# Extra products of ones on TensorE between the first scans of the head attention

### What is the reference?

```python
def _encoder_block(x, Wq, bq, Wk, bk, Wv, bv, Wo, bo, rel_bias, W1, b1, W2, b2):
    ...
    qm = q.reshape(d_batch * NB_HEADS, q_len, d_head)
    km = k.reshape(d_batch * NB_HEADS, q_len, d_head)
    vm = v.reshape(d_batch * NB_HEADS, q_len, d_head)
    att = jnp.einsum('nqd,nkd->nqk', qm, km)
    att = jax.nn.softmax(att, axis=-1)
    ...
    att_out = jnp.einsum('nqk,nkd->nqd', att + batch_pos, vm)
    ...

x = x + 0.5 * _L0_ffn_ref(_layernorm(x, axis=-1), ...)
x = x + _L0_attn_ref(_layernorm(x, axis=-1), ...)
x = x + 0.5 * _L0_ffn_ref(_layernorm(x, axis=-1), ...)
```

### Which lines change?

In the opening, before the first score, every second scan from the fifth on is followed by two products of the tile of ones with itself, read four times over (128 rows, 512 columns). They go into `o_ps`, which nothing has written yet, and no engine waits for them. There are 14 such pairs in unit 0 and 12 in unit 1, so 52 products. The wait for the constants now stands behind the fourth scan and not behind the last of unit 0.

```diff
+            def keep_busy(e):
+                if e % 2 == 1:
+                    ones = onesr[:, :].rearrange("p (o c) -> p o c", o=1).broadcast_to([P, 4, P])
+                    for k in range(2):
+                        nc.tensor.matmul(o_ps[:, :], onesr[:, :], ones, start=True, stop=True)
+
             pe.wait_ge(scan_loaded[0], 16 * LOADS)
-            for e in range(SCANS):
+            for e in range(BANKS):
                 scan(0, e)
             pe.wait_ge(constants_set, 4)
+            for e in range(BANKS, SCANS):
+                scan(0, e)
+                keep_busy(e)
             for e in range(LEAD * PAIR):
                 scan(1, e)
+                keep_busy(e)
             for u in range(UNITS):
                 step(u)
```

### What did one profiled run look like?

The page is one execution under the profiler, slowest core; times in us unless marked ns, Lnnn a source line. Parts: engine busy times, 40 slices in busy tenths (PEclk is TensorE's granted clock), DMA queues, the critical chain, the costliest instruction groups (busy, mean ns, idle before and its releaser), DMA issues. The chain is left out here.

```text
span 3005.3 us, 57103 instructions
## 1 busy us (share of the span) xinstructions
PE 2804.7 (93%) x21096; PEld 1721.4 (57%) x21096; DVE 2129.9 (71%) x3412; ACT 1802.1 (60%) x3507; POOL 803.1 (27%) x1290
## 2 busy tenths in 40 slices
PE   4988999997899999999999999999796699899999
PEld 2877888886543333333333333333253478788888
DVE  5545555545689999999999999999244555555454
ACT  3545343335268888888888888888643355443333
POOL 4652300002452233322233322200012654320000
PEclk8999999998779999999999999999897899999999
DMA  8994211106955455445455545342144699221100
GB/s 262 300 302 122 69 32 29 32 23 225 262 66 66 57 68 68 59 59 66 58 67 69 69 59 63 47 54 33 46 140 126 183 309 282 76 59 32 32 27 22
DMA packets 438780, 302.14 MB, mean 101 GB/s; under 512 B 164184, under 2 KB 415164, under 8 KB 438508
## 3 DMA queue, kind: packets, MB, share of 16 engines
q1 hardware_dynamic: 409708, 214.58, 35.2%
q0 software_dynamic: 28800, 83.92, 8.9%
HBM read 183.27 MB, written 118.78 MB: 101 GB/s over the span
## 5 line engine op out<-in xcount | busy, mean ns | idle before, releaser
L1582 DVE TENSOR_REDUCE mx_ha<-s_ps_ha 128x2 f32<-128x1024 f32 x1024 | 1249.9, 1222 | 38.6 <-PE s_ps_ha L1495 32.3
L1647 ACT ACTIVATE probs_ha<-s_ps_ha 128x512 f32<-128x512 f32 x2048 | 1112.2, 595 | 193.3 <-PE s_ps_ha L1507 47.1
L1495 PE MATMUL s_ps_ha<-ks_ha,qs_ha 48*128 48x512 f32 x2048 | 765.5, 455 | 14.7 <-PEq L952 11.8
L1507 PE MATMUL s_ps_ha<-qs_ha,ks_ha 50*128 50x512 f32 x2048 | 752.9, 447 | 0.0
L1516 PE MATMUL o_ps_ha<-probs_ha,vs_ha 128*32 128x256 f32 x8192 | 658.0, 393 | 1.4 <-DVE oT_ha L1610 1.4
L1495 PEld LDWEIGHTS s_ps_ha<-ks_ha,qs_ha 48*128 48x128 f32 x2048 | 309.5, 189 | 438.7 <-DVE mx_ha L1582 361.1
L908 ACT ACTIVATE probsT_a<-pT_ps_a 128x512 fp32r<-128x512 f32 x256 | 146.4, 597 | 422.3 <-PE pT_ps_a L778 422.3
L1516 PEld LDWEIGHTS o_ps_ha<-probs_ha,vs_ha 128*32 128x32 f32 x8192 | 161.6, 108 | 378.6 <-ACT probs_ha L1647 358.0
L1507 PEld LDWEIGHTS s_ps_ha<-qs_ha,ks_ha 50*128 50x128 f32 x2048 | 303.7, 186 | 11.5 <-ACT probs_ha L1647 11.1
L1446 POOL TENSOR_TENSOR onorm_ha<-oT_ha,rinv_ha 128x256 f32<-128x256 f32 x32 | 19.9, 622 | 911.5 <-DVE rinv_ha L1613 911.5
L821 DVE TENSOR_REDUCE nmax_a<-s_ps_a 128x1 f32<-128x2048 f32 x64 | 146.7, 2292 | 155.3 <-PE s_ps_a L767 155.3
(11 more groups left out here) (221 smaller groups left out, 3848.5 us busy)
## 6 DMA issues: line engine op xcount, KB each, us to landing
xs_p<-xs_d SPq DMA_DIRECT2D x282, 128.0 KB
ys_d<-y_p SPq DMA_DIRECT2D x66, 512.0 KB
qs_ha<-parts_d SPq DMA_DIRECT2D x192, 128.0 KB, 4.5
ks_ha<-parts_d SPq DMA_DIRECT2D x192, 128.0 KB, 5.2
parts_d<-parts_hp POOLq DMA_DIRECT2D x32, 512.0 KB, 7.9
xs_d<-y_p SPq DMA_DIRECT2D x6, 1024.0 KB, 12.3
leaf_w_p<-in_wa SPq DMA_DIRECT2D x4, 1048.0 KB
leaf_w_p<-in_wb SPq DMA_DIRECT2D x4, 1040.0 KB
```

The lines of the kernel that those rows point to most:

```text
L1495: nc.tensor.matmul(s1_ps[:, e % BANKS, :], qs[0:QKROWS, k, c, :], ks[0:QKROWS, k, g * 4:(g + 1) * 4, :].rearrange("p c t -> p (c t)"), sta ...
L1507: nc.tensor.matmul(out, ks[LOW:LOW + KR, k, c, :], qs[LOW:LOW + KR, k, first:first + 4, :].rearrange("p c t -> p (c t)"), start=True, stop ...
L1582: nc.vector.reduce_max(mx[:, at:at + 2], s1_ps[:, e % BANKS:e % BANKS + 2, :], AX_X).then_inc(s1_free, 1)
L1647: nc.scalar.activation(probs[:, (RC * u + c) % (LATE + 1), 4 * g:4 * g + 4, :].rearrange("p c t -> p (c t)"), s2_ps[:, turn % TURNS, :], A ...
```

### What were the times without the change?

| | before |
|---|---|
| median of three runs | 2998.22 us |
| lowest, highest | 2996.95, 3005.81 us |
| profiled execution | 3007.07 us |
| its span | 3005.3 us |
| TensorE busy | 2804.7 us (93%) |
| VectorE busy | 2129.9 us (71%) |
| ScalarE busy | 1802.1 us (60%) |
| GpSimd busy | 803.1 us (27%) |
| mean granted clock of TensorE | 0.961 |
| `scan_max` reductions (1024) | 1249.9 us busy, 1222 ns each, 38.6 us idle before them |
| scan products (2048) | 765.5 us busy, 455 ns each |

### Faster or slower?

Run time went up by 0.84%.

The kernel became slower: 3027.64 us, the median of ten runs (3020.69 to 3037.9), against 3002.78 us (2992.53 to 3009.94, ten runs) before. The ratio is 1.0084, with a 95% interval of 1.0068 to 1.0101, about 25 us.

What follows compares the result with a forecast made beforehand. The prediction took VectorE to bound the opening and the stage. 9.3 us regained from the slow clock less 2.3 us lost before its rise gave 7 us, 2998.2 to 2991 us, between 2984 and 3002.

Steps and rivals of the forecast that it cites:

- What bounds the opening: Opening of the head attention: VectorE's reductions bound it, about 1.26 us per pair of scans, and the stage to its end.
- The clock rises after some 5 to 8 us of extras: In the opening: the extra products raise the clock after some 5 to 8 us, four pairs, 2 to 3 us lost.
- The price of a pair: In the opening: four products take up to 2.04 us at low clock, less than half at full clock, under 1.26 us.
- The strongest way to slower: Opening: clock stays at 1.2 GHz, 26 pairs take 0.45 to 0.78 us more each, about 3012 us; slower 0.14.
- The 9.3 us to be won: Behind the first score: VectorE time lost to the slow clock, 9.8 us less 2% idle, returns if the clock rises early.

### Why was the prediction wrong?

**The main cause.** TensorE's clock stayed at 1.2 GHz through the whole opening, in which it was busy for 59.77 of 59.85 us, and at that clock a pair of scans with its two extra products takes 2.30 us against VectorE's 1.265 us. 26 pairs lose 26.9 us, and the first score came 26.5 us later. Of these 26.9 us, 26 x (1.70 - 1.265) = 11.3 us are the extra products' own time, as a run with extras of 48 rows shows, and 26 x 0.60 = 15.6 us come with the changes between 48 and 128 rows. The counter-test shows that it is the low clock at which they cost this much: with 16 products of ones in one stretch ahead of the same opening, the clock was at 1.00 through all 34.37 us of pairs, a pair took 1.32 us, and the kernel needed 3005.16 us against 3003.81 us before (ratio 1.0005, 0.9992 to 1.0017), where the change alone has a ratio of 1.0084.

**What bounds the opening: right.** The prediction took VectorE's reductions as the bound of the opening and of the stage. The stage's steady part is unchanged, VectorE busy 1118 of 1140 us before and after, and the loss is VectorE's wait for TensorE (61.1 us in the stage against 38.6 us in the first trace before).

**The clock rises after some 5 to 8 us of extras: this step failed.** The prediction read it from the stage that follows, where TensorE has almost only products of 128 rows. Here two products of 128 rows take turns with two of 48 rows, and the clock didn't rise in 58 us. With real values in place of ones it stayed down too, so it isn't the constant data. Two bursts of ones without scans between them brought it up, one of 32 after 3.3 us and one of 16 after 4.6 us. The Trainium skill, "TensorE: Matmul & The Clock Gate", Part 1, puts the rise at around 4 us into sustained matmul activity: the unbroken bursts come near it with 3.3 and 4.6 us, the mixed opening doesn't with none in 58 us, and the measurement decides. Products of 48 rows alone, with TensorE busy for 43.60 of 43.60 us, left the clock at 0.50 too, so the changes of row count aren't needed to keep it down. What it is in the mixture that does stays open: no run changed the share of full-height products in it or the length of their stretches.

**The price of a pair: the term was mis-sized.** The prediction put a pair with its extras, four products, at up to 2.04 us, the time of four scans back to back. That time holds the end of the last scan, which overlaps with whatever follows: with extras of 48 rows a pair took 1.70 us, and the kernel 3013.59 us against 3000.49 us. With extras of 128 rows it measured 2.30 us, since each change between 48 and 128 rows adds 0.3 us, in which the weight load isn't hidden. Per product the 1.70 us are 0.43 us; the same page of the Trainium skill, Part 1, gives 426.7 ns from start to start for 512 columns at the low clock, with which the trace agrees. At the high clock the term was too small as well: the prediction had less than half of 2.04 us, under VectorE's pace, and the pair measured 1.32 us, just over it. The strongest way to slower, a clock that stays down, was named with 12 to 20 us, and being slower had a chance of 0.14, which was too small: the trace held its evidence, 24 us of a full TensorE at 0.50 behind the first score.

**The 9.3 us to be won: mis-sized too.** The prediction took what VectorE idles behind the first score until the clock is up as the gain. The idle time was measured right in one trace, where the clock rose 24.3 us after the first score and VectorE idled 9.8 us, but that trace was an unusual one, as the prediction itself suspected. In two further traces of the kernel before, the clock rose some 6.6 us after it and VectorE idled 2.7 us. So there was nearly nothing to win: even with the clock raised ahead by 16 ones, the first score came 41.1 us behind the first reduction instead of 34.6 us, and the kernel was no faster. In the changed kernel the clock rose 15.6 us after the first score, with real values in its extras 4.4 us after it, though the same shapes of work stood ahead. The Trainium skill, "TensorE: Matmul & The Clock Gate", Part 1, says that the point of transition varies from run to run, by 500 ns either way. That it varies agrees, but the spread here was far wider, 6.6 to 24.3 us in three traces of one kernel, and the measurement decides.

**The path of the loss.** Nothing gave it back: the stage is VectorE's to its end, and the time from the start of the first reduction of scans to that of the last grew from 1312.9 us (two of the three traces before) to 1343.0 us. Of the growth, 26.9 us are the pairs', and the rest goes with the rise of the clock 15.6 us after the first score in that execution: with real values in the extras, where the clock rose after 4.4 us, it took 1338.2 us. The median of the whole kernel grew by 25 us.

### What carries over to other kernels?

Filler products cost all of their time beyond the slack that their engine has against its partner: at the low clock two scans took 0.85 of VectorE's 1.265 us, which left 0.4 us for fillers of 1.45 us. If the clock is to be raised, do it in one unbroken stretch of full-height products (it rose after 3.3 and 4.6 us of them here), and then see in the windows whether what follows holds it. With it up, the same fillers were nearly free, but they won nothing either, as two of the three traces before lost only 2.7 us behind the first score to the low clock. So before a wait near a clock change enters a sum, look at more than one trace: 9.8 us in one was 2.7 us in two others.

### What did the runs show of the hardware?

- A busy TensorE isn't enough for the clock: 58 us of scans (48 rows) and full products in turn, without a pause, left it at 0.50, and so did 43.60 us of 48-row products alone. Stretches of full products alone raised it after 3.3 and 4.6 us.
- The same mixture that didn't raise the clock held it: with the clock up first, it stayed at 1.00 for 34 us of pairs with extras. Scans alone, TensorE waiting between them, let it fall within 5 us.
- In the mixture the values made no difference: extras of ones and of real values gave the same pair of 2.30 us and the same clock of 0.50.
- The moment of the rise isn't fixed: in three traces of one kernel it came 6.6, 6.6 and 24.3 us after the first score.
- A change between 48 and 128 rows adds 1.15 - 0.85 = 0.30 us to two products of 512 columns at the low clock, at which each weight load starts together with its product. At the high clock two products with a change before them take 0.66 us.
